# A graph network's last stage: scale row on VectorE, diagonals on ScalarE, another order of groups

**Profile.** One profiled execution on the slowest core, in us unless ns is written; L12 is line 12 of the kernel. 1 busy time (PEld: TensorE's weight loads), 2 busy tenths in 40 slices (PEclk: granted clock), 3 DMA queues, 4 the chain that ended last, 5 costly groups with the idle time before them and its releaser, 6 DMA issues. The chain is left out here.

```text
span 1498.0 us, 18507 instructions
## 1 busy us (share of the span) xinstructions
PE 940.9 (63%) x4908; PEld 721.3 (48%) x4908; DVE 898.9 (60%) x2651; ACT 614.1 (41%) x1472; POOL 966.6 (65%) x913
## 2 busy tenths in 40 slices
PE   5403222232145111579949999999999999987964
PEld 4302222221134101457737777677777777765543
DVE  5466573556566453335426778777777777766256
ACT  5324331333333332123415555555555555554112
POOL 3477777777777775533437777777777777771023
PEclk9756555565555555879979999999999999999777
DMA  5677665666856655232237777777777777775202
GB/s 143 121 228 241 205 187 168 197 221 214 284 200 214 207 193 188 77 77 74 77 112 218 216 218 219 210 223 220 220 217 212 220 215 214 219 194 104 67 24 62
DMA packets 113268, 266.59 MB, mean 178 GB/s; under 512 B 26715, under 2 KB 60896, under 8 KB 107024
## 3 DMA queue, kind: packets, MB, share of 16 engines
q0 software_dynamic: 54560, 166.61, 38.3%
q1 hardware_dynamic: 56816, 97.03, 20.5%
q10 hardware_dynamic: 1792, 1.75, 0.4%
HBM read 195.82 MB, written 68.81 MB: 177 GB/s over the span
## 5 line engine op out<-in xcount | busy, mean ns | idle before, releaser
L684 POOL DMA_INDIRECT gath<-hp_d,chain_src x391 | 388.8, 994 | 131.4 <-issue 119.5
L1520 POOL DMA_INDIRECT gath<-pm_d,srcs x353 | 372.8, 1056 | 107.6 <-issue 105.5
L969 DVE SCALAR_TENSOR_TENSOR hist<-hist,smask,gath 128x256 f32<-128x256 f32 x390 | 188.9, 484 | 223.4 <-ACT gath L727 215.3
L727 ACT ACTIVATE gath<-gath,chain_w 128x256 f32<-128x256 f32 x391 | 167.2, 496 | 356.7 <-DMA gath<-hp_d,chain_src 356.7
L1570 PE MATMUL ps<-qw,halves 128*128 x1275 | 214.0, 276 | 51.9 <-DMA gath<-pm_d,srcs 26.5
L1611 DVE TENSOR_TENSOR acc<-ps,acc 112x272 f32 x425 | 187.0, 440 | 77.2 <-DVE acc L1611 47.2
L1572 PE MATMUL ps<-gath,ident 128*128 128x256 f32 x706 | 212.0, 382 | 0.0
L861 PE MATMUL ps<-win_hot,node_hot 128*112 128x28 bf16 x391 | 43.3, 249 | 244.3 <-DVE win_hot L1095 244.3
L1570 PEld LDWEIGHTS ps<-qw,halves 128*128 128x128 bf16 x1275 | 125.5, 98 | 138.3 <-issue 75.8
L1532 ACT ACTIVATE gath<-ps 128x512 f32<-128x512 f32 x178 | 106.2, 597 | 193.3 <-PE ps L1572 193.2
L1591 PE MATMUL ps<-gath,place 128*112 128x272 f32 x706 | 177.1, 393 | 1.0 <-ACT place L1553 1.0
(11 more groups left out here) (277 smaller groups left out, 1447.2 us busy)
## 6 DMA issues: line engine op xcount, KB each, us to landing
hist_d<-hist SPq DMA_DIRECT2D x48, 1024.0 KB, 4.6
key<-node_row_d SPq DMA_DIRECT2D x107, 112.0 KB
pm_d<-pm_b SPq DMA_DIRECT2D x7, 896.0 KB, 5.1
gath<-hp_d,chain_src POOLq DMA_INDIRECT x391, 3.0
gath<-pm_d,srcs POOLq DMA_INDIRECT x353, 4.1
hp_d<-hpo SPq DMA_DIRECT2D x7, 448.0 KB, 3.2
hb_d<-hb_b SPq DMA_DIRECT2D x7, 448.0 KB, 5.2
qw<-hb_d SPq DMA_DIRECT2D x7, 448.0 KB, 7.1
```

The source lines that it names most:

```text
L684: eng.indirect_dma_start(row_at(j), None, hp_d[:, :], bass.IndirectOffsetOnAxis(ap=chain_src[:, j:j + 1], axis=0)).then_inc(got[q % RINGG] ...
L727: eng.activation(row_at(j), row_at(j), ACT.Copy, scale=chain_w[:, j:j + 1]).then_inc(gw_ready, 1)
L969: eng.scalar_tensor_tensor(out=state_at(j), in0=state_at(j - 1) if j else first_state[:, :], scalar=smask[:, j:j + 1], in1=row_at(j), op0= ...
L1520: eng.indirect_dma_start(gath3(g % RING)[:, k, 0:2 * D], None, pm_d[:, :], bass.IndirectOffsetOnAxis(ap=srcs[:, g * SG + k:g * SG + k + 1] ...
```

**Timings so far.**

| what | value |
|---|---|
| median of three runs | 1499.56 us |
| profiled execution | 1499.85 us, span 1498.0 us |
| granted TensorE clock, mean | 0.794 of full |
| last stage | from 1382 us to the end, 7 groups |
| diagonals, `dg` L1799, VectorE | x7, mean 616 ns |
| u sum, L1808, VectorE | x14, mean 614 ns |
| y sum, L1818, VectorE | x7, mean 1222 ns |
| statistics, L1821 and L1825, VectorE | x28, mean 413 and 157 ns |
| power, L1708, GpSimd | x7, mean 1014 ns |
| shift `nb`, L1831, VectorE | x7, mean 1991 ns |
| norm, L1771, ScalarE | x28, mean 586 ns |
| 128 x 112 activation of the stage before, L1553, ScalarE | x425, mean 377 ns |
| scale row, L1703, GpSimd | x7, mean 2341 ns |
| sum with x, L1837, VectorE | x7, mean 1213 ns |

**Task.**

```python
agg = agg / jnp.maximum(deg, 1.0)[:, None]
agg = agg * (1.0 + 0.5 * jnp.tanh(upd_gamma)) + upd_beta
upd_in = jnp.concatenate([node_embeddings, agg], axis=-1)
updated = _gelu(upd_in @ up_W1 + up_b1) @ up_W2 + up_b2
y = node_embeddings + updated
mu = jnp.mean(y, axis=-1, keepdims=True)
var = jnp.mean((y - mu) ** 2, axis=-1, keepdims=True)
return (y - mu) / jnp.sqrt(var + 1e-05) * ln_g + ln_b   # and x + this
```

**Patch.** The product with the scale row moves from GpSimd into VectorE's `put`, ahead of the sum with x. The diagonals are made by ScalarE, with one scaled copy of the identity for each window, two groups ahead. The rows of group 0 follow its update directly on TensorE and VectorE, and the rows of group 1 come one place later. `put(i)` comes one place earlier in VectorE's queue, and the shift `nb` is made after it. The last group is normalised, multiplied, summed and stored in halves.

```diff
+            parts = [[(0, GN)]] * (NG - 1) + [[(0, GN // 2), (GN // 2, GN)]]
...
             @block.gpsimd
             def _(eng):
-                def gain_rows(i):
-                    eng.wait_ge(yn_ready, i + 1)
-                    y3 = y[i % 3][:, :].rearrange("p (k d) -> p k d", k=GN)
-                    eng.tensor_tensor(y3, y3, bc(lng[:, :], GN), ALU.mult).then_inc(gained, 1)
-
                 for i in range(NG):
                     g = slice(i * GN, (i + 1) * GN)
                     eng.wait_ge(var_ready, i + 1)
                     eng.tensor_tensor(rs[:, g], ve[:, g], power[:, 0:GN], ALU.pow).then_inc(rs_ready, 1)
-                    if i >= 1:
-                        gain_rows(i - 1)
-                gain_rows(NG - 1)
...
                 turn_types(0)
-                for i in range(NG + 1):
-                    if i < NG:
-                        update(i)
+                for i in range(NG):
+                    update(i)
                     if i + 1 < NG:
                         turn_types(i + 1)
-                    if i >= 1:
-                        rows_y(i - 1)
+                    if i != 1:
+                        rows_y(max(i - 1, 0))
+                rows_y(NG - 1)
 
             @block.scalar
             def _(eng):
+                def diagonal(i):
+                    if i == 0:
+                        eng.wait_ge(rd_ready, 3)
+                    if i >= 2:
+                        eng.wait_ge(u_ps, 2 * (i - 1))
+                    for k in range(GN):
+                        t = i * GN + k
+                        ins = eng.activation(dg[i % 2][:, k * WIN:(k + 1) * WIN], ident[0:WIN, 0:WIN], ACT.Copy, scale=rd[:, t:t + 1])
+                    ins.then_inc(dg_ready, 1)
+
...
                 def norm(i):
                     eng.wait_ge(nb_ready, i + 1)
-                    for k in range(GN):
-                        t = i * GN + k
-                        yk = y[i % 3][:, k * D:(k + 1) * D]
-                        ins = eng.activation(yk, yk, ACT.Identity, scale=rs[:, t:t + 1], bias=nb[:, t:t + 1])
-                    ins.then_inc(yn_ready, 1)
-
+                    for k0, k1 in parts[i]:
+                        for k in range(k0, k1):
+                            t = i * GN + k
+                            yk = y[i % 3][:, k * D:(k + 1) * D]
+                            ins = eng.activation(yk, yk, ACT.Identity, scale=rs[:, t:t + 1], bias=nb[:, t:t + 1])
+                        ins.then_inc(yn_ready, 1)
+
+                diagonal(0)
+                diagonal(1)
                 take_types(0)
...
+                    if i + 2 < NG:
+                        diagonal(i + 2)
                     if i >= 2:
                         norm(i - 2)
...
-                def diagonal(i):
-                    if i >= 2:
-                        eng.wait_ge(u_ps, 2 * (i - 1))
-                    eng.tensor_tensor(dg[i % 2][:, :].rearrange("p (k n) -> p k n", k=GN), bc(ident[0:WIN, 0:WIN], GN),
-                                      bi(rd[:, i * GN:(i + 1) * GN], WIN), ALU.mult).then_inc(dg_ready, 1)
...
                     eng.tensor_scalar(ve[:, g], mv3[:, g, 1], 1e-5, None, ALU.add).then_inc(var_ready, 1)
+
+                def shifts(i):
+                    g = slice(i * GN, (i + 1) * GN)
                     eng.wait_ge(rs_ready, i + 1)
                     eng.scalar_tensor_tensor(out=nb[:, g], in0=mv3[:, g, 0], scalar=-1.0, in1=rs[:, g],
                                              op0=ALU.mult, op1=ALU.mult).then_inc(nb_ready, 1)
 
                 def put(i):
-                    eng.wait_ge(gained, i + 1)
-                    xg = group(x, i)
-                    eng.tensor_tensor(xg, y[i % 3][:, :], xg, ALU.add).then_inc(out_ready, 1)
-
-                diagonal(0)
-                for i in range(NG + 3):
-                    if i + 1 < NG:
-                        diagonal(i + 1)
+                    for n, (k0, k1) in enumerate(parts[i]):
+                        eng.wait_ge(yn_ready, i + n + 1)
+                        yp = y[i % 3][:, k0 * D:k1 * D]
+                        y3 = yp.rearrange("p (k d) -> p k d", k=k1 - k0)
+                        eng.tensor_tensor(y3, y3, bc(lng[:, :], k1 - k0), ALU.mult).then_inc(gained, 1)
+                        eng.wait_ge(gained, i + n + 1)
+                        xp = x[:, (i * GN + k0) * D:(i * GN + k1) * D]
+                        eng.tensor_tensor(xp, yp, xp, ALU.add).then_inc(out_ready, 1)
+
+                update(0)
+                rows_y(0)
+                shifts(0)
+                update(1)
+                for i in range(2, NG + 1):
                     if i < NG:
                         update(i)
-                    if 1 <= i <= NG:
-                        rows_y(i - 1)
-                    if i >= 3:
-                        put(i - 3)
+                    rows_y(i - 1)
+                    put(i - 2)
+                    shifts(i - 1)
+                put(NG - 1)
```

More of the change, by code:

```diff
@@ L1684, in _, with put_windows @@
                                   hb_d[i * GW4:(i + 1) * GW4, :].rearrange("(k p) d -> p k d", p=WIN)).then_inc(hb_in[i], 16)
+                def put_windows(t0, t1):
+                    eng.dma_start(out[t0 * WIN:t1 * WIN, :].rearrange("(k p) d -> p k d", p=WIN), x3[:, t0:t1, :]).then_inc(stored, 16)
                 for i in range(NG - 1):
                     eng.wait_ge(out_ready, i + 1)
-                    eng.dma_start(out[i * GW4:(i + 1) * GW4, :].rearrange("(k p) d -> p k d", p=WIN),
-                                  x3[:, i * GN:(i + 1) * GN, :]).then_inc(stored, 16)
+                    put_windows(i * GN, (i + 1) * GN)
                 eng.wait_ge(out_ready, NG)
+                put_windows((NG - 1) * GN, NT - 2)
+                eng.wait_ge(out_ready, NG + 1)
                 full = (NT - 1) * WIN
                 whole = LAST // 16 * 16
-                eng.dma_start(out[(NG - 1) * GW4:full, :].rearrange("(k p) d -> p k d", p=WIN),
-                              x3[:, (NG - 1) * GN:NT - 1, :]).then_inc(stored, 16)
+                put_windows(NT - 2, NT - 1)
                 eng.dma_start(out[full:full + whole, :], x3[0:whole, NT - 1, :]).then_inc(stored, 16)
                 eng.dma_start(out[full + whole:N, :], x3[whole:LAST, NT - 1, :]).then_inc(stored, 16)
-                eng.wait_ge(stored, 16 * (NG + 2))
+                eng.wait_ge(stored, 16 * (NG + 3))
             @block.gpsimd
             def _(eng):
-                def gain_rows(i):
-                    eng.wait_ge(yn_ready, i + 1)
-                    y3 = y[i % 3][:, :].rearrange("p (k d) -> p k d", k=GN)
-                    eng.tensor_tensor(y3, y3, bc(lng[:, :], GN), ALU.mult).then_inc(gained, 1)
                 for i in range(NG):
@@ L1793, in _ @@
                 eng.reciprocal(rd[:, :], deg[:, :]).then_inc(rd_ready, 1)
-                eng.wait_ge(rd_ready, 3)
-                def diagonal(i):
-                    if i >= 2:
-                        eng.wait_ge(u_ps, 2 * (i - 1))
-                    eng.tensor_tensor(dg[i % 2][:, :].rearrange("p (k n) -> p k n", k=GN), bc(ident[0:WIN, 0:WIN], GN),
-                                      bi(rd[:, i * GN:(i + 1) * GN], WIN), ALU.mult).then_inc(dg_ready, 1)
                 def update(i):
```

**Outcome.** Faster: a run takes 1.6% less time than it did.

The kernel takes 1475.32 us (median of 10 runs, 1468.05 to 1479.04) against 1499.61 us before (10 runs): a ratio of 0.9835, with a 95% interval of 0.9813 to 0.9856. The profiled execution took 1477.83 us, its span is 1475.7 us.

A forecast was written before the change was run, and what follows sets the result against it. With no engine full, a ring was taken to bound the last 113 us. Gaining 18 us up to the sixth group's y, plus a shorter tail, made 21 us, less 1 for the slow clock: 1479 us, range 1471 to 1489.

The forecast's parts named there:

- a ring: Last stage: type products wait for a VectorE diagonal queued behind the previous group's rows; TensorE idles 4.47 us in one step.
- the tail: From the sixth group's y to the end: 20.4 us before, about 17.5 after, without the 2.29 us wait for GpSimd.
- The rival: Last stage: GpSimd's 2.3 us product and the shift stalled behind it were the cost; no chance given.
- TensorE's step: One group's step in the last stage: 9.0 us of products at the fast clock, just over VectorE's 8.2 us.
- Four steps: From the second group's y at about 1420 us to the sixth's at about 1456 instead of 1474, 9.0 us each.
- GpSimd's power: In VectorE's step of 8.2 us: 1.0 us lost should the power shut VectorE out.
- Rows of the first group early: Start of the last stage: first rows about 7 us earlier, the second group's y at about 1420 us as before.
- the diagonals from ScalarE: Start of the last stage: about 1 us lost because ScalarE makes the diagonals.
- The clock: Last stage: TensorE loses its 3 to 4 us gaps and should stay fast; slow throughout would give 1502 us.
- the 1 us taken back for the clock: Last stage: 1 us taken off the 21 us gain for a stretch at the slow clock.

**Why the prediction was right, and where its terms were off.**

**The main cause of the gain is the diagonals' move to ScalarE, which takes VectorE's queue out of a ring that TensorE waited in.** Before, the type products of a group (its diagonals times its sums by edge type) waited for a diagonal that VectorE made only after the rows of the group before, and those rows waited for TensorE: 17.6 us of waiting in the last stage, 4.0 us of it where the stage begins and 4.5 us in some single steps. Moved alone into the kernel before, with all of GpSimd's work left as it was, the diagonals shorten the last stage (from the sum of the degrees to the end) from 115.9 to 96.7 us: 19.3 of the 26.3 us that the whole change brings (89.6 us). Put back alone on VectorE in the kernel after, they cost 17.6 us (107.3 us). Whether another place in VectorE's own queue would have cut the ring as well was not tried.

**The move of the gain product (the product with the scale row) to VectorE is the second part.** Alone in the kernel before it brings 10.1 us (105.9 us), since it shortens the same ring; the two overlap. On top of the diagonals' move it brings the last 7.0 us (96.7 to 89.7 us, with the new places of the sum and of the shift `nb`, and without the new order of groups and the halves of the last group). Mostly these are the last two steps and the tail, where VectorE nearly alone sets the pace (in the first of the two steps it still waits 0.5 and 0.7 us for TensorE's rows): the steps go from 9.4 and 8.0 to 7.5 and 5.7 us, the last y to the end from 16.1 to 14.1 us. The medians of the whole kernel do not show these 7 us, as the diagonals alone bring it to 1475.95 us (4 runs) and the whole change to 1475.32; they do show that the product's place matters, as with it alone put back on GpSimd the kernel took 1485.17 us (4 runs). The rival, that GpSimd's 2.3 us products and the shift that they stall on VectorE were the main cost, falls: with both still there and the diagonals moved, TensorE waited no more than 0.5 us a step for u, VectorE's sum.

**TensorE's step, forecast 9.0 us from its products at the fast clock.** Right: 8.5 to 8.6 us measured in the three full steps. The sum of busy times was a little high, as the records of neighbouring products overlap. The fourth step was mis-sized: it has no type products and took 7.5 us. Four steps were forecast at 36 us and took 33.1.

**The tail, from the sixth group's y (the sum of its rows and the residual) to the last sum, forecast 17.5 us.** It took 15.3, against 20.4 before. The forecast let VectorE lose 1.0 us a step to GpSimd's power. In fact VectorE's gain product went first and kept its 1.22 us; it was the power that was stretched, from 1.01 to 1.91 us, and it ended before the shift wanted it. So VectorE's tail steps were 5.7 and 5.8 us and not 7, and in the steps before the tail it was idle for 1.7 of 8.5 us, where the forecast gave it 8.2 us of work.

The Trainium skill, "SBUF — State Buffer", section "Who interferes with whom", says that a VectorE instruction with two inputs in SBUF contends with a GpSimd instruction that reads SBUF, and that "Issue order, not op shape, decides who blocks." The traces agree both ways round: before, the shift that came second behind GpSimd's product took 2.29 us, where it took 0.16 us in the first group, with no such product beside it; after, the power that came second behind VectorE's product took 1.91 us. The first group's shift before:

```profile
1414.81 0.16 DVE L1831 SCALAR_TENSOR_TENSOR nb_c<-mv_c,rs_c 112x4 f32<-112x4 f32 x1 [1.17 <-POOL rs_c L1708]
```

**Rows of the first group early.** The forecast was that the first y comes 7 us earlier and the second at the same time as before. Both held: 20.8 against 28.3 us into the stage, and 38.4 against 38.2. The second held because small terms cancel: TensorE starts 0.6 us later on the diagonals from ScalarE (1 us was forecast), waits 0.5 us more, and is busy 0.9 us less. So the new order is no gain. Without it, and with the last group whole, the second y starts 36.8 us into the stage, and the stage takes the same 89.7 us: the order loses the 1.6 us that the halves save. That loss is in two waits that the new order makes, shown by TensorE's timeline after:

```profile
1401.65 5.07 PE L1741 MATMUL ps<-upw,u 128*112 128x256 f32 x16 [1.55 <-ACT u L1792]
...
1412.56 1.01 PE L1728 MATMUL ps<-tt,em 16*128 16x448 f32 x2 [0.93 <-DVE u L1813]
```

The rows of the first group wait 1.55 us for its Gelu, and the update of the third group waits 0.93 us for the second group's u, which now stands behind the first group's rows on VectorE. With the old order TensorE waits 0.71 us in their place. It is not the clock: from the first type products to the second group's last row TensorE is busy for 32.6 us with the new order and 32.8 with the old, at a mean granted clock of 0.68 and 0.67.

**The clock.** The step "TensorE loses its gaps, so it should stay at the fast clock" held for the steady part only: the windows 1424 to 1451 us show a granted clock of 1.00, the level of 2.4 GHz throughout, against 0.73 to 0.84 in the windows from 1416 to 1459 us before. It failed around the second group, where rows took 4.50 us instead of 3.71 and the type products 1.68 instead of 0.94, after a wait of 0.93 us. The prediction had 1 us for that; the stretch from 1414.6 to 1424.3 us cost 1.7 us in the update's second half, 0.7 in the type products and 0.8 in the rows, 3.2 together. In the stage the same products took 72.2 us instead of 81.4, so 9.2 us of TensorE's busy time went with the clock. Up to the end of the sixth group's rows, where TensorE still sets most of the pace, the stage took 90.5 us before and 71.4 after; TensorE was busy for 73.6 and 65.8 us of it and idle for 16.8 and 5.6. So by this sum of one profile each, 11.2 of these 19.1 us are waits that are gone and 7.8 are products at the faster clock. No run changes the clock alone: with spare products in three of the gaps, one step fell from 14.0 to 12.0 us and two did not fall.

The Trainium skill, "TensorE: Matmul & The Clock Gate", section "HAM oscillation — how this bites in real kernels", tells of waits between short stretches of products after which every stretch starts at the slow clock again. The trace before agrees: after each wait of 3.4 to 4.5 us for a diagonal the rows took 4.75 to 5.94 us instead of 3.71. The granted clock fell elsewhere too, after shorter waits, as told at the end.

Together: steps 2.9 us better than forecast and the tail 2.2, against 0.2 lost at the second y and 0.8 gained in the last stores, which the sum left out. The stage gained 26.3 us in the profiles where 21 were forecast, 20 with the 1 us taken back for the clock; the medians differ by 24.3 us, and 1475.3 us were measured where 1479 were forecast.

**What to carry to other kernels.**

When an in-order engine makes a small operand for another engine behind work that waits for that same engine, the operand closes a ring; look in the timeline for the wait that such a small operation ends, and give it to an engine that can run ahead. Price a stall by what is waiting for it: the same 2.3 us stall of a shift cost most in the ring and in the tail, and at most 0.3 us a step beside running products once the ring was cut. Of several parts made together, take each out once: here the new order of groups lost 1.6 us and the halves of the last group saved 1.6 us.

**What was not expected of the hardware.**

The granted clock was also lower in stretches where TensorE had hardly been idle. In the kernel after it went down at 1414.6 us, in the middle of an update, behind a wait of 0.93 us. With the diagonals alone moved it went down at about 1443 us, with waits of 0.52 and 0.19 us in the two steps before. TensorE's timeline of that kernel:

```profile
1441.09 1.15 PE L1734 MATMUL ps<-dg,acc 112*128 112x112 f32 x8
1442.16 1.01 PE L1731 MATMUL ps<-tt,em 16*128 16x448 f32 x2
1443.10 1.91 PE L1734 MATMUL ps<-dg,acc 112*128 112x112 f32 x8
1444.81 4.56 PE L1744 MATMUL ps<-upw,u 128*112 128x256 f32 x16
```

The same eight records take 1.15 and then 1.91 us, two microseconds apart. With the rows at 4.56 instead of 3.71 us, this stretch cost 0.76 + 0.85 = 1.6 us.
